# Graph attention with residual and layer norm: moving the code of a conditional second round within two engines' programs

### Which function is being tuned?

```python
# x: 8192 x 256 f32; adj: 8192 x 8192 int32 of 0 and 1, few ones
h = x @ W.T
src = h @ a1
dst = h @ a2
e = leaky_relu(src[:, None] + dst[None, :], negative_slope=0.2)
e = where(adj == 0, -9e15, e)
h_prime = softmax(e, axis=1) @ h
y = x + h_prime
out = (y - y.mean(-1)) / sqrt(y.var(-1) + 1e-5)
```

### What was edited?

The second round's code leaves the head of the two programs. The first round's loop now follows the program's opening directly, without a jump; a branch behind the loop leads over the second round's code to the first round's epilogue. For ScalarE the epilogue is made a function of its own, which both rounds call.

```diff
+        def act_epilogue(act, r):
             act.wait_ge(summed, (r + 1) * BLOCKS)
             nc.scalar.copy(row_sum_parts[:, :], sum_ps[:, :]).then_inc(sums_copied, 1)
             nc.scalar.preload_act_table(ACT.Sqrt)
...
             nc.scalar.preload_act_table(ACT.Exp)
-            act.br("act_first_round")
+            act.wait_ge(vectors_turned, 1)
+            nc.scalar.copy(src_vec[:, :, :], acc[:, 0, 0, 0:2 * FK].rearrange("p (k n) -> p k n", k=FK)
+                           ).then_inc(src_vec_ready, 1)
...
+            act_round(act, 0)
+            act.br("act_first_epilogue")
             with nc.body("act_second_round", valid_engines=[ENGINE.Activation]):
                 nc.scalar.preload_act_table(ACT.Exp)
                 act.wait_ge(node_v_one, 1)
                 act_round(act, 1)
+                act_epilogue(act, 1)
                 act.br(block.end_bb)
-            with nc.body("act_first_round", valid_engines=[ENGINE.Activation]):
...
-                act_round(act, 0)
+            with nc.body("act_first_epilogue", valid_engines=[ENGINE.Activation]):
+                act_epilogue(act, 0)
                 act.wait_ge(flag_ready, 1)
                 flag = act.value_load(unsafe[0:1, 0:1], min_val=0, max_val=1)
                 act.br_cmp(flag, 0, "act_second_round", "act_done", "IS_GT")
...
             nc.vector.memset(log_top[:, :], -LOG_TOP).then_inc(constants_ready, 1)
-            dve.br("vec_first_round")
+            dve.wait_ge(vectors_turned, 2)
+            nc.vector.tensor_copy(dst_vec[:, :], acc[:, 1, 0, 0:F]).then_inc(dst_vec_ready, 1)
...
+            vec_round(dve, 0, None)
...
+            nc.vector.tensor_reduce(worst[:, 2:3], dst[:, :], AX.X, ALU.max,
+                                    apply_absolute_value=True).then_inc(tests_step, 1)
+            dve.br("vec_first_epilogue")
             with nc.body("vec_second_round", valid_engines=[ENGINE.DVE]):
...
-            with nc.body("vec_first_round", valid_engines=[ENGINE.DVE]):
...
+            with nc.body("vec_first_epilogue", valid_engines=[ENGINE.DVE]):
                 dve.wait_ge(tests_step, 1)
                 vec_epilogue(dve, 0, chain(dve, norm_step))
```

More of the change, by code:

```diff
@@ L579, in _ @@
             nc.scalar.preload_act_table(ACT.Exp)
-            act.br("act_first_round")
+            act.wait_ge(vectors_turned, 1)
+            nc.scalar.copy(src_vec[:, :, :], acc[:, 0, 0, 0:2 * FK].rearrange("p (k n) -> p k n", k=FK)
+                           ).then_inc(src_vec_ready, 1)
+            act.wait_ge(constants_ready, 1)
+            act_dst(act, 0, range(len(batch(0))))
+            for h in range(HALVES):
+                act.wait_ge(src_ready, h + 1)
+                at = slice(h * BANK, (h + 1) * BANK)
+                nc.scalar.activation(row_ps[:, at], row_ps[:, at], ACT.Exp, bias=log_top[:, 0:1],
+                                     scale=SLOPE - 1.0).then_inc(row_q_ready, 1)
+            act_round(act, 0)
+            act.br("act_first_epilogue")
             with nc.body("act_second_round", valid_engines=[ENGINE.Activation]):
@@ L736, in _ @@
             nc.vector.memset(log_top[:, :], -LOG_TOP).then_inc(constants_ready, 1)
-            dve.br("vec_first_round")
+            dve.wait_ge(vectors_turned, 2)
+            nc.vector.tensor_copy(dst_vec[:, :], acc[:, 1, 0, 0:F]).then_inc(dst_vec_ready, 1)
+            dve.wait_ge(dst_vec_ready, 1)
+            x_dst_product(dve, nc.vector, x_dst_vec, 0)
+            vec_scale_x(dve, 0)
+            vec_round(dve, 0, None)
+            nc.vector.tensor_reduce(worst[:, 0:1], row_ps[:, :], AX.X, ALU.max)
+            nc.vector.tensor_reduce(worst[:, 1:2], row_ps[:, :], AX.X, ALU.min).then_inc(row_q_tested, 1)
+            make_w_lo(dve, nc.vector, last_lo_ready, 0, BLOCKS - 1)
+            dve.wait_ge(dots_step, BATCHES)
+            nc.vector.tensor_reduce(worst[:, 2:3], dst[:, :], AX.X, ALU.max,
+                                    apply_absolute_value=True).then_inc(tests_step, 1)
+            dve.br("vec_first_epilogue")
             with nc.body("vec_second_round", valid_engines=[ENGINE.DVE]):
```

### What does the profiler show before the change?

One profiled execution on the slowest core, in us unless ns is written; L12 is line 12 of the kernel. 1 busy time (PEld: TensorE's weight loads), 2 busy tenths in 40 slices (PEclk: granted clock), 3 DMA queues, 4 the chain that ended last, 5 costly groups with the idle time before them and its releaser, 6 DMA issues.

```text
span 218.1 us, 2702 instructions; the slowest of 8 cores (216.3 to 218.1 us)
## 1 busy us (share of the span) xinstructions
PE 207.5 (95%) x794; PEld 148.3 (68%) x794; DVE 185.2 (85%) x192; ACT 133.3 (61%) x309; POOL 162.5 (75%) x77
## 2 busy tenths in 40 slices
PE   8789999999999999999999999999999999999980
PEld 6434556574767777686888585858885788888860
DVE  0327699999997959999999999989989999995483
ACT  2225876598667565857872959495747865345362
POOL 0022899879999999897998989696979797990120
PEclk9999999999999999999999999999999999999987
DMA  5999999999999999967564899665663710000014
GB/s 97 231 326 322 300 332 331 309 340 326 332 336 322 312 331 325 265 218 186 182 197 114 230 263 307 213 200 188 201 188 106 212 67 0 0 3 0 0 54 149
DMA packets 14950, 45.87 MB, mean 210 GB/s; under 512 B 1360, under 2 KB 3920, under 8 KB 14928
## 3 DMA queue, kind: packets, MB, share of 16 engines
q1 hardware_dynamic: 14928, 45.62, 67.6%
HBM read 44.57 MB, written 1.05 MB: 209 GB/s over the span
## 4 chain that ended last, share of the span: by engine, by line
PE 75%; POOL 8%; DMA 5%; issue 4%; DVE 2%; SPq 2%; ACT 1%; DVEq 0%; ACTq 0%; POOLq 0%
PE acc L798 56%; PE acc L812 16%; POOL w_lo L345 6%; DMA adj_sb<-adj 5%; POOL x_work L319 2%; PE sum_ps L846 1%; ACT res L573 1%; POOL x_lo L326 1%; SPq L409 1%; PE row_ps L846 1%; PE sum_ps L862 1%; SPq L412 1%; DVE w L610 1%; SPq L390 1%; DVE res L691 0%
## 5 line engine op out<-in xcount | busy, mean ns | idle before, releaser
L345 POOL TENSOR_TENSOR w_lo<-w,w_hi 128x1024 fp32r<-128x1024 f32 x49 | 117.2, 2412 | 16.5 <-DVE x_lo L326 12.6
L610 DVE SCALAR_TENSOR_TENSOR w<-row_ps,node_q,adj_sb 128x1024 f32<-128x1024 f32 x63 | 80.5, 1277 | 9.1 <-PE acc L812 5.2
L530 ACT CAST w_hi<-w 128x1024 fp32r<-128x1024 f32 x50 | 52.3, 1046 | 47.7 <-DVE w L610 45.0
L644 DVE SCALAR_TENSOR_TENSOR sum_ps<-w,node_v,sum_ps 128x1024 f32<-128x1024 f32 x63 | 80.5, 1278 | 0.3
L798 PE MATMUL acc<-w_hi,x_hi 128*128 128x512 f32 x200 | 58.4, 413 | 0.1
L798 PE MATMUL acc<-w_lo,x_hi 128*128 128x512 f32 x200 | 54.4, 393 | 0.8 <-POOL w_lo L345 0.6
L798 PE MATMUL acc<-w_hi,x_lo 128*128 128x512 f32 x200 | 53.6, 389 | 0.0
L812 PE MATMUL acc<-w,x_whole 128*128 128x512 f32 x112 | 50.3, 593 | 0.7 <-DVE w L620 0.5
L319 POOL TENSOR_TENSOR x_work<-x_sb,dst_vec 128x1024 f32<-128x1024 f32 (+1 forms) x15 | 34.8, 2317 | 15.9 <-DMA x_sb<-x_quads 15.9
L798 PEld LDWEIGHTS acc<-w_hi,x_hi 128*128 128x128 f32 x200 | 37.4, 188 | 13.2 <-issue 5.4
L798 PEld LDWEIGHTS acc<-w_lo,x_hi 128*128 128x128 f32 x200 | 37.1, 188 | 10.6 <-POOL w_lo L345 3.2
(11 more groups left out here) (57 smaller groups left out, 75.4 us busy)
## 6 DMA issues: line engine op xcount, KB each, us to landing
adj_sb<-adj SPq DMA_DIRECT2D x63, 512.0 KB, 11.1
x_sb<-x_quads SPq DMA_DIRECT2D x6, 1024.0 KB, 17.2
x_sb<-x_quads SPq DMA_DIRECT2D x3, 512.0 KB, 16.4
rows_t<-x_rows_t SPq DMA_DIRECT2D x2, 512.0 KB, 8.5
res<-x_rows SPq DMA_DIRECT2D x1, 1024.0 KB, 11.1
out<-res SPq DMA_DIRECT2D x4, 256.0 KB, 2.8
x_sb<-x_quads SPq DMA_DIRECT2D x2, 256.0 KB, 7.6
adj_sb<-adj SPq DMA_DIRECT2D x2, 256.0 KB, 9.9
```

The lines of the kernel that those rows point to most:

```text
L345: ops.tensor_tensor(w_lo[:, b % RING, :], w[:, b % RING, :], w_hi[:, b % RING, :].bitcast(F32), ALU.subtract).then_inc(made, 1)
L530: nc.scalar.copy(w_hi[:, b % RING, :], w[:, b % RING, :]).then_inc(hi_ready, 1)
L610: nc.vector.scalar_tensor_tensor(w[:, b % RING, :], row_ps[:, :], node_q[:, b:b + 1], adj_block(b).bitcast(U32), ALU.max, ALU.min).then_in ...
L644: made = nc.vector.scalar_tensor_tensor(sum_ps[:, :], w[:, b % RING, :], v, sum_ps[:, :], ALU.mult, ALU.add)
```

### How long did it take before?

| | before |
|---|---|
| median of 3 runs | 218.67 us |
| profiled execution, its time | 219.97 us |
| profiled execution, span of its slowest core (6) | 218.1 us |
| TensorE matmuls busy | 207.5 us (95%) |
| VectorE busy | 185.2 us (85%) |
| GpSimd busy | 162.5 us (75%) |
| ScalarE busy | 133.3 us (61%) |
| HBM, mean over the span | 209 GB/s |

### What was expected?

The prediction took TensorE, busy for 95% of the span, to bound the kernel where the change acts. With 0 removed at the start and 0 added at the epilogue it gave 218.7 us, range 217.9 to 219.7.

### Faster or slower?

The kernel needs nearly the same time, 0.32% less.

The changed kernel takes 218.19 us (median of 22 runs, 217.54 to 220.49) against 218.92 us before (22 runs, 218.49 to 219.65). The ratio is 0.9968, 95% interval 0.9954 to 0.9981: faster by 0.3%, or 0.7 us, where no change was forecast. Runs in which one die was disturbed are left out of the comparisons.

The account below looks back on a forecast made before the run.

Parts of the forecast that it names:

- The start gives nothing back: ScalarE and VectorE at the kernel's start: removing jumps saves 0, their cost fitting into waits of 3.90 and 5.86 us.
- The new jumps fit into the waits at the epilogue: Ahead of the first round's epilogue: added jumps cost 0; ScalarE has 4.2 us of room, VectorE 3.3 us.
- The strongest way to the other side: Epilogue: piecewise code fetch makes ScalarE pass its 4.2 us by 1 to 2 us, about 220.2 us; slower chance 0.15.

### Why was the prediction wrong?

The prediction was 218.7 us, no change: nothing removed at the start, nothing added at the epilogue. The kernel takes 218.19 us against 218.92 before, 0.3% faster, with an interval (0.9954 to 0.9981) that excludes no change. The time lies inside the forecast range of 217.9 to 219.7 us, but the account behind it has one term wrong. That the figure came so near is in part luck: it was taken from three runs of the kernel before with a median of 218.67 us, and 22 runs gave 218.92.

**The main cause.** Before, ScalarE's and VectorE's first jump went over the second round's code, and each had new code fetched over the DMA engines between 1.5 and 3 us, while the first loads were being issued and were landing. The change moves those fetches to 190 to 198 us, where the DMA engines are nearly idle and the jumps delay nothing. The run that shows it kept the new order of loop and epilogue and put jumps to distant code back at the start of both programs: its ratio to before was 0.9998 (0.9978 to 1.0018). The same order without these jumps had 0.9965 (0.9946 to 0.9984), as the change itself, 0.9968. In the mean span of all cores, which is steadier, the two stand at 216.13 and 215.65 us and before at 216.39: the early jumps account for 0.48 of 0.74 us, and what gives the remaining 0.26 us was not found. The clock is not the cause: the mean granted clock was 0.992 to 0.993 in all of these kernels. The Trainium skill ("Runtime: NRT & Kernel Launch", section "Instruction fetch mechanics") says that an engine streams its code by a DMA queue of its own and that a taken branch to code outside the window it holds forces a DMA fetch first. The traces agree: the first instruction packet follows the branch over the second round by about 1 us (branches at 0.77 and 0.86 us, packets from 1.67 us on), and where the branch is not there, none comes before 20 us.

**"The start gives nothing back."** This is the step that failed: the term was put at 0, and the jumps at the start cost about 0.5 us. It rested on ScalarE and VectorE resuming right behind TensorE, at 5.91 and 6.88 us, in waits of 3.90 and 5.86 us. That reading was true, on all eight cores within 0.04 us, and it stayed true: after the change they resume at 5.98 and 6.95 us on the slowest core. The jump itself took 2.5 to 3.9 us where it could be read, less than the waits. But this asks only whether the engine that jumps is late. The fetch is also traffic, and others felt it: SyncE's two issues of rows_t took 1.67 to 2.02 us instead of about 1.3 on 17 of the 32 cores of the four profiled kernels with an early fetch, and on none of the 32 of the four without. The very first load, W_a, landed at 4.56 us on the mean of the cores before and at 3.71 after.

**"The new jumps fit into the waits at the epilogue."** Right. The idle times there are 1.53 us and 3.24 us after the change, and the same two numbers in a kernel without any jump there; that kernel's ratio to before is 0.9985 (0.9962 to 1.0008), no better than the change's. The room was even larger than reckoned: the prediction let ScalarE's jump begin when the cast ends, and it is taken when the cast starts, 1.04 us earlier.

**The strongest way to the other side, a jump of 5 to 6 us.** At the epilogue it did not come about, but the price was not absurd: with the jumps moved to about 9 to 11 us, into full DMA queues, ScalarE stood idle for 5.1 to 7.2 us and the kernel took 222.84 us. Most of that loss came by another way, however: TensorE ran out of work, and on five of eight cores its granted clock stood at 0.50 for 3.4 or 6.8 us behind it. Those cores ended at 219.3 to 220.7 us, the three others at 216.7 to 217.3. That the start bounded the price to "under 3.90 us" was true of the start alone.

**What stays open.** How so little code delays so much. On one core two packets at 1.5 to 2 us took 20.9% of 16 engines for 0.5 us, that is 1.7 us of one engine; spread over 16 it would be 0.1 us, and the kernel lost 0.5 to 0.7. That SyncE's hold-up of 0.4 to 0.7 us is what carries it is not shown: in the kernel before, the five cores with the hold-up formed the weights of block 1 at 16.47 us on the mean, the three without it at 16.63. Two of the three other kernels with an early fetch show no difference between such cores either; in the one with ScalarE's jump alone the two held-up cores came later (16.70 against 15.84). Nor did the hold-up go with the time: with ScalarE's jump alone it was seen on two cores and nothing was gained (ratio 1.0009, mean span 216.55 us), with VectorE's alone on five (0.9990, 216.06 us). W_a's later landing made TensorE start later on two of the eight cores before (4.93 and 5.23 us instead of 4.65) and on none after. The weights of block 1 were formed at 16.53 us before and 15.45 after on the mean of the cores, and TensorE turned the sums at 199.77 and 198.27; but these are two single executions, the first of them 1 us above its median, and the run with the jumps put back has a profile in which neither is late (15.61 and 198.60). And with the jumps moved to 9 to 11 us, the three cores whose clock didn't fall formed their first weights about 2 us later than before and ended only about 0.5 us later: a lead at the first weights is not kept one for one. The packets of 7 to 11 us, which follow the early jumps, were not tried apart from those before 3 us.

### What carries over to other kernels?

Code is loaded by the same DMA engines as data. Put rarely taken code where the jump over it falls into a time with idle DMA queues and an engine that has work queued or waits anyway, not at the start and never among saturated loads. When a jump or any fetch is weighed, look not only at whether its own engine resumes late, but also at the issues and landings of everybody's loads at that moment, and at whether TensorE is left without work. And repeat the same program before reading a cause out of one pair of profiles: here its first weights moved by 0.7 us from one profile to the next.

### What did the runs show of the hardware?

- A jump over the second round's code brings one packet of about 8 KB at once (one per core before 3 us with one such jump, two with two) and one more later (at 7 to 11 us); without a jump none comes before 20 us. No run has a jump over a short distance at the start, so what such a one costs is not shown.
- From the branch to the first instruction behind it passed 2.5 to 3.0 us on ScalarE and 3.0 to 3.9 us on VectorE at the start of the kernel. Behind full queues the packets took until 14 to 15 us for a branch at 10.5 us on the slowest core (3.8 to 5.2 us from branch to packet over the cores), and ScalarE's next instruction ran 5.5 to 7.6 us behind the branch. Where the queues were nearly idle, around 192 us, the packet followed about 1 us behind the branch, and the whole jump fitted into the 2.58 us between the branch and the copy.
- The branch instruction itself is short: 0.03 us on ScalarE, 0.05 us on VectorE in its records. The Trainium skill ("Advanced Engine Details and Errata", section "Control Flow Timing") puts a branch at about 51 ns, and VectorE's records agree with it (47 to 53 ns); the fetch behind it is what costs.
- A branch is taken ahead of the work that its engine has queued: VectorE's at 192.96 us, with reductions running until 197.52.
- The costs of the two early jumps don't add: mean spans of 216.55 and 216.06 us with one left, 216.37 with both, 215.50 to 215.67 with none.
- The stall of a code fetch shows only as "issue" in the idle times, and the traffic only in the queue named "instruction"; DMA issues of another engine grow longer beside it, from 1.30 to as much as 2.02 us for a pair.
- A TensorE without work can cost more than the wait: after it had stood from 14.39 us on, it was granted 1.2 instead of 2.4 GHz for 6.8 us from 16.9 us, on a core that ended at 220.7 us, where cores of the same run without the fall ended at 216.7 to 217.3.
